# Ternary weights of a bit-linear FFN, made beside the cross attention instead of behind it

## The edit

- All twelve weight chunks are loaded from the start on ScalarE's own queue, and ScalarE sums one chunk's magnitude in each of the steps 0 to 11. In step 12 the mean and its inverse are made.
- In steps 13 to 18 VectorE and GpSimd each take one chunk per step and round it in one pass (multiply, add 1.5 x 2^23). ScalarE then writes the sign of the rounded value minus 1.5 x 2^23 as bf16, up to two chunks per step and one after the last step.
- Per batch, VectorE no longer takes the maximum and the minimum of x: GpSimd subtracts the mean, and VectorE takes the largest magnitude of that a step later. Mean and variance come from VectorE's aggregate instruction, and VectorE no longer copies one column of the statistics.
- GpSimd makes the scales of batches 0 to 7 in step 12, and those of batches 8 to 15 in the FFN's first step.
- x is loaded a step ahead without a wait, the loops of this stage are unrolled.

```diff
+def all_steps(lag, step):
+
+    for t in range(B + lag):
+        step(lambda k: Batch(None, t - k) if 0 <= t - k < B else None, t)
+
...
+        def finish_scales(link, batches, weights_known):
+
+            g = nc.gpsimd
+            hi, a, b = (t[:, batches] for t in (xmax, u16[0], u16[1]))
+            r, v, sq, half = rstd[:, batches], var[:, batches], t16[2][:, batches], root[:, batches]
+            link(g.tensor_scalar(vare[:, batches], v, LN_EPS, None, ALU.add))
+            link(g.tensor_tensor(r, vare[:, batches], half, ALU.pow))
+            link(g.tensor_tensor(sq, r, r, ALU.mult))
+            link(g.tensor_tensor(a, sq, v, ALU.mult))
+            link(g.tensor_scalar(a, a, RMS_EPS, None, ALU.add))
+            link(g.tensor_tensor(b, a, half, ALU.pow))
+            link(g.tensor_tensor(r, r, b, ALU.mult))
+            link(g.tensor_tensor(hi, hi, r, ALU.mult))
+            link(g.tensor_scalar(hi, hi, Q_EPS, None, ALU.max))
+            link(g.tensor_tensor(a, hi, half, ALU.pow))
+            link(g.tensor_tensor(a, a, a, ALU.mult))
+            link(g.tensor_tensor(a, a, r, ALU.mult))
+            link(g.tensor_scalar(qs[:, batches], a, 127.0, None, ALU.mult))
+            link(g.tensor_scalar(hi, hi, 1.0 / 127.0, None, ALU.mult))
+            weights_known()
+            link(g.tensor_scalar(c1[:, batches], hi, wmean[:, 0:1], None, ALU.mult))
+            link(g.tensor_scalar(c2[:, batches], hi, wmean[:, 1:2], None, ALU.mult))
+            link(g.tensor_tensor(c2sq[:, batches], c2[:, batches], c2[:, batches], ALU.mult))
+            return g.tensor_scalar(c2sq[:, batches], c2sq[:, batches], 1.0 / F, None, ALU.mult)
+
         early, late = slice(0, EARLY), slice(EARLY, B)
+        first, second = slice(0, FIRST), slice(FIRST, B)
...
-        raw_loaded = [sem(f"raw_loaded{i}") for i in range(3)]
+        raw_loaded = [[sem(f"raw_loaded{i}_{c}") for c in range(WN // (1, 2, 2)[i])] for i in range(3)]
...
+            xc = [sb("xc", [P, D], F32, part)[:], mask_words[:].bitcast(F32)]
...
+            SUMMED = 3 * WN
+            LAST = B + 2
...
             @block.sync
             def _(sp):
-                def load_weights(m, c=0, b=None, stage=0):
-
-                    k = (KT, KT, FT)[m]
-                    tiles = bass.ds(b.at(k // WN, -k * stage) if stage else c * (k // WN), k // WN)
-                    sp.dma_start(raw[m].rearrange("p (k f) -> p k f", k=k)[:, tiles, :], w_srcs[m][:, tiles, :])\
-                        .then_inc(raw_loaded[m], 16)
-
-                def step(at, stage):
+                def load_x(b):
+                    sp.dma_start(x[:, b, :], x_in[b]).then_inc(x_loaded[b % 4], 16)
+
+                load_x(0)
+
+                def step(at, t):
+                    if t + 1 < B:
+                        load_x(t + 1)
                     if b := at(0):
-                        settle(sp, root_set)
-                        wait(sp, p1_stats, b.at(1, -1))
-                        sp.dma_start(b.of(x), x_in[bass.ds(b.at(1), 1), :, :].rearrange("a p d -> (a p) d"))\
-                            .then_inc(x_loaded[b.p], 16)
-                    if b := at(1):
-                        settle(sp, root_set)
                         wait(sp, p1_scores, b.at(1, -1))
-                        n = bass.ds(b.at(1), 1)
-                        sp.dma_start(ctxT[b.p][:], ctxT_in[n, :, :].rearrange("a (k p) m -> p (a k) m", p=P))\
+                        sp.dma_start(ctxT[b.p][:], ctxT_in[b.off].rearrange("(k p) m -> p k m", p=P))\
                             .then_inc(ctxT_loaded[b.p], 16)
-                        if b.i is None and b.off == 0:
-
+                        if t == 0:
                             sp.dma_start(mask_words[:], mmask_in.rearrange("b m -> (b m)").partition_broadcast(P))\
                                 .then_inc(mask_loaded, 16)
-                    if b := at(2):
-                        settle(sp, root_set)
+                    if b := at(1):
                         wait(sp, p1_read, b.at(1, -1))
-                        sp.dma_start(ctxn[b.p][:], ctx_in[bass.ds(b.at(1), 1), :, :].rearrange("a p d -> (a p) d"))\
-                            .then_inc(ctxn_loaded[b.p], 16)
-                    if (b := at(0)) and b.i is None and b.off in (2, 3):
-                        for c in range(2):
-                            load_weights(0, 2 * (b.off - 2) + c)
-                    if (b := at(0)) and stage in (1, 2):
-                        load_weights(stage, b=b, stage=stage)
-                run_steps(sp, 3, step, (WN, 2 * WN, 3 * WN))
+                        sp.dma_start(ctxn[b.p][:], ctx_in[b.off]).then_inc(ctxn_loaded[b.p], 16)
+                all_steps(1, step)
...
             @block.scalar
             def _(act):
-                def step(at, stage):
+                for m in range(3):
+                    k = (KT, KT, FT)[m]
+                    for c in range(WN):
+                        tiles = slice(c * (k // WN), (c + 1) * (k // WN))
+                        act.dma_start(raw[m].rearrange("p (k f) -> p k f", k=k)[:, tiles, :], w_srcs[m][:, tiles, :])\
+                            .then_inc(raw_loaded[m][c // (1, 2, 2)[m]], 16)
+
+                def magnitude(n):
+                    m, c = divmod(n, WN)
+                    act.wait_ge(raw_loaded[m][c // (1, 2, 2)[m]], (16, 32, 32)[m])
+                    wait(act, w_abs, n)
+                    nc.scalar.activation(scrap, raw[m][:, c * WCH:(c + 1) * WCH], ACT.Abs,
+                                         accum_out=wsum[:, m, c:c + 1]).then_inc(w_abs, 1)
+
+                def sign(n):
+
+                    m, c = divmod(n, WN)
+                    act.wait_ge((w_round_dve, w_round_pool)[n % 2], n // 2 + 1)
+                    s = slice(c * WCH, (c + 1) * WCH)
+                    nc.scalar.activation(tern[m][:].rearrange("p k f -> p (k f)")[:, s], raw[m][:, s], ACT.Sign,
+                                         bias=unmagic[:, 0:1]).then_inc(w_signed, 1)
+
+                def step(at, t):
...
-                    if (b := at(0)) and stage:
-
-                        m = stage - 1
-                        act.wait_ge(raw_loaded[m], 16 * WN)
-                        act.wait_ge(w_abs, b.at(1, -WN))
-                        n = b.at(1, -WN * stage)
-                        nc.scalar.activation(scrap, raw[m][:, bass.ds(b.at(WCH, -WCH * WN * stage), WCH)], ACT.Abs,
-                                             accum_out=wsum[:, m, bass.ds(n, 1)]).then_inc(w_abs, 1)
-                run_steps(act, 3, step, (WN, 2 * WN, 3 * WN))
-                for m in range(3):
-                    act.wait_ge(w_inv, 1)
-                    for c in range(WN):
-                        s = slice(c * WCH, (c + 1) * WCH)
-                        nc.scalar.activation(raw[m][:, s], raw[m][:, s], ACT.Copy, bias=MAGIC,
-                                             scale=winv[:, m:m + 1]).then_inc(w_rounded, 1)
+                    if t < SUMMED:
+                        magnitude(t)
+                    j = t - SUMMED - 1
+                    if j == 0:
+                        act.wait_ge(w_ones, 2)
+                    if 1 <= j:
+                        sign(2 * j - 1)
+                    if 0 <= j:
+                        sign(2 * j)
+                all_steps(3, step)
+                sign(3 * WN - 1)
...
+                nc.gpsimd.memset(unmagic[:], -MAGIC).then_inc(w_ones, 1)
+                link = Link(pool, pre_link)
+
+                def round_weights(n):
+                    m, c = divmod(n, WN)
+                    s = slice(c * WCH, (c + 1) * WCH)
+                    nc.gpsimd.tensor_scalar(raw[m][:, s], raw[m][:, s], winv[:, m:m + 1], MAGIC, ALU.mult, ALU.add)\
+                        .then_inc(w_round_pool, 1)
+
+                def step(at, t):
                     if b := at(0):
                         pool.wait_ge(p1_stats, b.at(1, 1))
                         wait(pool, p1_xn, b.at(1, -1))
                         nc.gpsimd.tensor_tensor(rs[b.p][:], ve[b.p][:], root[:, 0:1], ALU.pow)\
                             .then_inc(p1_rstd, 1)
-                run_steps(pool, 0, step)
-
-                link, g = Link(pool, pre_link), nc.gpsimd
-                pool.wait_ge(p1_done, B)
-                finish_stats(link, slice(0, B))
-
-                link(g.tensor_tensor(xmax[:], xmax[:], mean[:], ALU.subtract))
-                g.tensor_tensor(xmin[:], mean[:], xmin[:], ALU.subtract).then_inc(pre_ends, 1)
-                link(g.tensor_tensor(rstd[:], vare[:], root[:], ALU.pow))
-
-                link(g.tensor_tensor(t16[2][:], rstd[:], rstd[:], ALU.mult))
-                link(g.tensor_tensor(u16[0][:], t16[2][:], var[:], ALU.mult))
-                link(g.tensor_scalar(u16[0][:], u16[0][:], RMS_EPS, None, ALU.add))
-                link(g.tensor_tensor(u16[1][:], u16[0][:], root[:], ALU.pow))
-                link(g.tensor_tensor(rstd[:], rstd[:], u16[1][:], ALU.mult))
```

(128 more changed lines are left out.)

## The program it belongs to

```python
x = x + L0_xattn(layernorm(x), ctx, mask)      # softmax(x ctx^T / sqrt(512)) ctx
x = x + L0_ffn(layernorm(x), w_gate, w_up, w_down)
x = x + L1_xattn(layernorm(x), ...)            # 32 heads, rotary
x = x + L1_ffn(layernorm(x), ...)              # 12 experts, top 2

def _weight_quant(w):                          # each of the three FFN weights
    scale = 1.0 / clip(mean(abs(w)), EPS)
    return round(clip(w * scale, -1.0, 1.0)) / scale
def _act_quant(x):
    scale = 127.0 / clip(max(abs(x), axis=-1), EPS)
    return round(clip(x * scale, -128.0, 127.0)) / scale
def _bitlinear(x, w):
    return act_quant(rmsnorm(x)) @ weight_quant(w).T
L0_ffn: bitlinear(silu(bitlinear(x, w_gate)) * bitlinear(x, w_up), w_down)
```

## Where the time went without the edit

| | before |
|---|---|
| time, median of 3 runs | 1140.94 us (1138.25 to 1141.74) |
| the profiled execution | 1138.98 us, span 1137.2 us |
| PE, DVE, ACT, POOL busy in the span | 81%, 74%, 64%, 46% |
| 60 to 100 us: PE, DVE, ACT, POOL busy | 22.82, 37.42, 24.68, 6.75 us |
| 100 to 140 us: PE, DVE, ACT, POOL busy | 12.26, 27.23, 24.25, 24.50 us |
| granted TensorE clock in these two windows | 0.82, 0.62 |

### Its profile

The page is one execution under the profiler, slowest core; times in us unless marked ns, Lnnn a source line. Parts: engine busy times, 40 slices in busy tenths (PEclk is TensorE's granted clock), DMA queues, the critical chain, the costliest instruction groups (busy, mean ns, idle before and its releaser), DMA issues. The chain is left out here.

```text
span 1137.2 us, 25918 instructions
## 1 busy us (share of the span) xinstructions
PE 918.9 (81%) x8712; PEld 573.3 (50%) x8712; DVE 842.3 (74%) x1649; ACT 724.3 (64%) x1270; POOL 521.4 (46%) x569
## 2 busy tenths in 40 slices
PE   5661588999984899999999999999999998617630
PEld 3440233444441466666666666666666665316520
DVE  6899588888871578788878888888788878573236
ACT  2568465767752588877887787778877877304320
POOL 1015452000015555865586558655865574215640
PEclk9786789999996999999999999999999999857775
DMA  9950220000004510101110101011101100055459
GB/s 327 379 180 10 74 75 1 0 0 0 0 1 158 204 34 25 44 14 41 34 43 12 39 32 42 12 39 32 41 12 40 33 21 11 20 166 157 162 206 364
DMA packets 56495, 87.69 MB, mean 77 GB/s; under 512 B 5104, under 2 KB 27632, under 8 KB 55408
## 3 DMA queue, kind: packets, MB, share of 16 engines
q1 hardware_dynamic: 50288, 70.09, 18.1%
q0 software_dynamic: 3840, 12.59, 3.3%
q10 hardware_dynamic: 2304, 4.20, 1.0%
HBM read 59.06 MB, written 27.79 MB: 76 GB/s over the span
## 5 line engine op out<-in xcount | busy, mean ns | idle before, releaser
L897 POOL TENSOR_TENSOR sm<-sm,mx 128x512 f32<-128x512 f32 x128 | 138.1, 1099 | 103.5 <-DVE mx L1099 97.5
L973 ACT ACTIVATE pT<-bank 128x512 f32<-128x512 f32 x256 | 139.0, 599 | 31.5 <-PE bank L1247 31.5
L968 ACT ACTIVATE sm<-sm 128x512 f32<-128x512 f32 x256 | 151.0, 641 | 11.0 <-POOL sm L897 10.8
L1247 PE MATMUL bank<-ident_f,sm 128*128 128x128 f32 x1024 | 137.1, 274 | 3.1 <-ACT sm L968 2.7
L1247 PEld LDWEIGHTS bank<-ident_f,sm 128*128 128x128 f32 x1024 | 116.2, 141 | 25.6 <-ACT sm L968 7.6
L1094 DVE TENSOR_TENSOR sm<-bank,amask 128x512 f32<-128x512 f32 x128 | 82.3, 685 | 35.1 <-PE bank L1237 33.9
L1106 DVE TENSOR_REDUCE mx<-bank 128x4 f32<-128x512 f32 x128 | 82.2, 684 | 16.2 <-PE bank L1237 16.2
L556 POOL TENSOR_TENSOR rr<-sc,root 128x1 f32<-128x1 f32 x16 | 8.8, 551 | 171.8 <-DVE sc L642 171.8
L1260 PE MATMUL bank<-pT,vaug 128*32 128x128 f32 x2048 | 82.5, 279 | 0.0
L1110 DVE TENSOR_TENSOR sm<-bank,mx 128x512 f32<-128x512 f32 x128 | 81.8, 681 | 0.0
L1099 DVE TENSOR_REDUCE mx<-sm 128x4 f32<-128x512 f32 x128 | 81.2, 676 | 0.0
(11 more groups left out here) (283 smaller groups left out, 2397.8 us busy)
## 6 DMA issues: line engine op xcount, KB each, us to landing
yrows<-oad SPq DMA_DIRECT2D x32, 256.0 KB, 3.1
attn_w<-yrows SPq DMA_DIRECT2D x16, 512.0 KB, 9.7
w_raw<-experts_dram SPq DMA_DIRECT2D x16, 288.0 KB, 2.9
wsplit<-w_two SPq DMA_DIRECT2D x16, 288.0 KB, 2.1
w_all<-wsplit SPq DMA_DIRECT2D x2, 2304.0 KB, 12.1
x<-x_dram SPq DMA_DIRECT2D x16, 256.0 KB, 6.2
ctxT<-ctxT_dram SPq DMA_DIRECT2D x16, 256.0 KB, 5.7
ctxn<-ctx_dram SPq DMA_DIRECT2D x16, 256.0 KB, 5.3
```

The source lines that it names most:

```text
L897: nc.gpsimd.tensor_tensor(sm4[n % 4][:], sm4[n % 4][:], bc(mx4[n % 4][:].rearrange("p (h a) -> p h a", a=1), [P, 4, P]), ALU.subtract).the ...
L968: nc.scalar.activation(sm4[n % 4][:], sm4[n % 4][:], ACT.Exp).then_inc(exp_done, 1)
L973: nc.scalar.activation(pT[n % 4][:].rearrange("p h q -> p (h q)"), bank[BP[n % 2]][:], ACT.Copy)\
L1247: ins = nc.tensor.transpose(bank[BP[n % 2]][:, j * P:(j + 1) * P], sm4[n % 4][:, j, :], ident_f[:])
```

## A guess before measuring

The prediction took VectorE to bound the cross attention, followed by a 29.5 us tail with TensorE idle. Its terms (minus 23, minus 11, plus 10, plus 5, plus 5, plus 8) summed to minus 6: 1141 becomes 1135 us, range 1119 to 1149.

## On the chip

Run time stayed within half a per cent, up by 0.47%.

The change made the kernel slower: 1146.87 us median (1146.42 to 1147.79, 4 runs) against 1140.85 us (1138.25 to 1141.74, 4 runs), a ratio of 1.0047 with a 95% interval of 1.0029 to 1.0065. The profiled spans are 1137.2 us before and 1146.1 us after; these two executions are 8.8 us apart (1138.98 and 1147.79 us), the medians 6.0 us, so stretches read from the traces add up to somewhat more than the medians show.

What follows compares the result with a forecast made beforehand.

Steps and rivals of the forecast that it cites:

- weights first, on a queue of their own, in long rows: Start of the attention: early batches starve of transfers and their ScalarE steps wait for weight chunks, plus 8 us.
- The other terms: Tail minus 23, reductions minus 11, VectorE roundings plus 10, GpSimd's scale chain plus 5, late scales in the FFN plus 5.
- The prediction's own way to a slower time: Early batches: weight queue takes nearly all bandwidth some 40 us, three or four batches pass; ends at 1150 us; slower: 0.25.
- The work left behind the last batch: Tail of 29.5 us between last batch and FFN: some 6 us remain, one GpSimd rounding and one ScalarE sign pass; minus 23.
- One VectorE reduction less per batch: Cross attention, each of 16 batches: two VectorE reductions of about 0.68 us become one; minus 11 us.
- The roundings on VectorE and the wait for GpSimd's chain of scales: Among the batches: six VectorE roundings with waits between engines, plus 10; GpSimd's chain of about 10 us against slack, plus 5.
- The second half of the scales, moved into the FFN: FFN: the late half of the scales runs ahead of the weight split, the second batch's scale waits behind it; plus 5.

## Afterwards

### Why the prediction was wrong

**The main cause.** The kernel became 6 us slower because all 12.6 MB of weights are now asked for at the start, at the same time as what the first batches need. With only this part put into the kernel before, that kernel went from 1141.5 to 1160.1 us, 18.6 us slower. With only the time of asking altered in the changed kernel (two chunks at the start, then one per step, on the same queue) it took 1136.55 us, 0.9963 times the kernel before instead of 1.0047 times. Both tests agree with the trace, in which VectorE's first score instruction moved from 10.48 to 33.77 us: the whole loss, and more, lies there.

**The step that failed.** The prediction named this effect (weights first, on a queue of their own, in long rows, so that the early batches starve and ScalarE's steps wait for weight chunks) and put it at plus 8 us. This term was mis-sized: it measured 23.3 us at the first score instruction. The other terms were minus 14 together; in the traces the rest of the kernel is 8.9 - 23.3 = 14.4 us shorter, so no other part of the sum was far off as a whole. (The 8.9 us are between the two profiled executions; the medians are 6.0 us apart.) Half of the mechanism failed too. ScalarE did not wait for weight chunks: in the first 150 us of the changed kernel the trace shows no wait of it for a weight transfer. Instead it was held in issuing the transfers until 27.7 us, and the sum has no term for this. The prediction's own way to a slower time, weights taking nearly all the bandwidth until some 40 us and an end at 1150, came close in time to the 1146.87 us, but it let three or four batches through in those 40 us, and the second batch's score instruction is at 38.81 us. The diff gives a reason to put the term higher: step 0 sums one of the twelve chunks, and the other eleven are asked for without waiting for anything, beside the first batches' x and context.

**What kind of waiting it is.** The most visible sign is ScalarE's stream held for 22.3 us in issuing the last four chunks, and in the changed kernel this wait ended last. But it is not the cause by itself. When the same bytes were read in 8 KB rows instead of 2 KB rows, the hold shrank to 5.67 us and the kernel still took 1148.09 us: the second batch's transposed context arrived only for a score instruction at 38.02 us. When the mask was sent first, the time was 1148.62 us. With the down weight issued in later steps, which takes away both the hold and 4 MB, it was 1140.67 us, and with the mask first as well 1142.52 us: the first score instruction stayed at 25.6 us, now because x and the transposed context were late. Each repair only uncovered the next transfer that shares with the same bytes.

**How the bytes were shared.** In the first 30 us of the changed kernel ScalarE's queue moved 1644 rows and SyncE's 1672 (the profile's packets, some of them the small ones that end a transfer), but 9.39 and 1.66 MB. It is so in each stretch in which both had work: 303 and 302 from 6 to 12 us, 413 and 420 from 12 to 20 us, 518 and 514 from 20 to 28 us. The Trainium skill, "DMA: Bandwidth & Descriptors", section "Queues, rings and completion order", says that each transfer engine goes round the queues it has work for, a packet of descriptors at a time. The trace agrees as far as it shows it: the shares were near equal in rows, 1644 to 1672, and not in bytes; how many rows a turn has is not shown here.

**What was right.** The work left behind the last batch: the prediction put its shrinking at minus 23; from the score instruction of batch 14 to the FFN it is 19.6 us shorter, with rounding still in that stretch. One VectorE reduction less per batch: put at minus 11 for 16 batches; ten steps without rounding were 8.5 us shorter. That is 0.85 us a step and more than the 0.68 us of the reduction; a copy was dropped and the loops were unrolled as well, and no run separates these. The roundings on VectorE and the wait for GpSimd's chain of scales: put at plus 15; the four steps up to batch 14 are 9.3 us longer, of which 5.5 us is one wait of VectorE for GpSimd, and the remaining rounding steps are in the stretch of the tail. The second half of the scales, moved into the FFN: put at plus 5; VectorE waits up to 7.8 us for GpSimd there and the FFN falls back by 5.3 us. So the rest of the change is worth having: with the weights paced the kernel is 0.9963 times the kernel before.

**What stays open.** What ScalarE's hold costs apart from the bytes is not shown: the run that issued the down weight later took both away, and the run with longer rows also gave the weights a larger share. That the lengthened VectorE instructions beside GpSimd's rounding cost what the trace suggests was not tried in a run of its own.

### What to carry to other kernels

A transfer that nobody needs yet costs what it displaces: on a queue of its own it did not wait its turn behind the urgent ones here, it took its share from them, and with rows of 8 KB (later 2 KB) against 2 KB and 512 B it took 85% of the bytes of the first 30 us. Issue it at the pace at which it is used, a step or two ahead, and count in the first steps which bytes must land before the first instruction of each engine. When several waits appear at the same place, removing one and finding the time unchanged is a reason to look for what they have in common.

### What the runs showed that was not expected

- Issuing transfers can hold an engine that has computing to do. Four issues of 1 MB took ScalarE 22.33 us when eight transfers of 1 MB were ahead of them on its queue and each had 512 rows of 2 KB, and 5.67 us when each had 128 rows of 8 KB; issued one per step, each took 0.37 to 0.39 us. SyncE, on the other queue, was held too: one issue of 256 KB took 5.95 us at 4.24 us of the timeline, and still 5.06 us with the weights paced (0.50 us in the kernel before).
- GpSimd and VectorE slow each other. GpSimd's rounding of 128x2048 took 2.16 us in the one step in which VectorE's own rounding did not run into it, and 2.94 to 2.95 us in the other five; VectorE's 128x512 normalisation beside it took 1.68 us instead of 0.54. From the timeline of the changed kernel:

```profile
101.30 2.94 POOL L380 TENSOR_SCALAR raw<-raw,winv 128x2048 f32<-128x2048 f32 x1
...
102.84 1.68 DVE L431 TENSOR_SCALAR xn<-x,mv,rs 128x512 f32<-128x512 f32 x1
```

VectorE's instruction begins inside GpSimd's and ends 0.28 us after it. The Trainium skill, "SBUF — State Buffer", section "SBUF: two separate sides", describes a port pair that the two engines share as an exclusive lock for a whole instruction; the 1.68 us against 0.54, with the end just behind GpSimd's, agree with that.
